# Softmax share as the exponential of score minus log of the running sum, with the low parts moved one step on and half of the value product moved to ScalarE and GpSimd

### What does this kernel compute?

```python
xn = (x - mean(x)) / sqrt(var(x) + 1e-5)            # over the features
h = layer_norm(xn) * gamma + beta
keys = h @ Wk.T + bk
values = h @ Wv.T + bv
key_att = keys @ Wka.T + bka
e = exp(key_att / sqrt(256))
share = e / cumsum(e, axis=1)                        # over the tokens
attn = cumsum(share * keys, axis=1) * values
ffn = dequantise(quantise(xn)) @ dequantise(quantise(w)).T + bias   # blocks of 32, scaled
out = x + attn + ffn
```

### What was edited?

The share is no longer made by two multiplications. VectorE now computes scaled score minus the log of the sum, straight from the score's PSUM bank into `sums` (`subtract_log`), and ScalarE takes the exponential of that with the score's bias into `w` (`share`). GpSimd multiplies the keys by it once, and its second product (`divide`) is gone. The score's bank is held until `subtract_log` has read it. The low parts of `z` and `d` move from the step in which the high part was made to the start of GpSimd's following step. The upper half of the product with the values leaves VectorE: ScalarE copies the value product with its bias from PSUM to the new buffer `val1`, and GpSimd multiplies it by the pooled keys. The orders on all four engines change. In the diff, the semaphores' declarations and the special steps 0 and 1 are left out; GpSimd's step 1 becomes the same as the later ones.

```diff
...
+        val1 = sb("val1", [P, 2, S])
...
                 def turn_back(pair):
                     if runs(n, -2):
-                        wait(pe, attn_done, 2 * (n - 2) + 2)
+                        wait(pe, attn0_done, n - 1)
+                        wait(pe, attn1_done, n - 1)
...
-                        wait(pe, w_done, 2 * (n - 1) + 1 + h)
+                        wait(pe, diff_done, 2 * (n - 1) + 1 + h)
                         product(G[2 * h], ATT, h, z_turned[:, k % Z_RING], att_done)
...
                         if h == 0 and k > 1:
-                            wait(pe, attn_done, 2 * (n - 2) + 2)
+                            wait(pe, val1_done, n - 1)
...
                         if h == 0:
-                            wait(pe, attn_done, 2 * (n - 2) + 1)
+                            wait(pe, attn0_done, n - 1)
                             if k == 1:
                                 pe.wait_ge(zlo_first, 4)
                         elif runs(n, 0):
                             wait(pe, keys_done, 2 * n + 1)
                         else:
-                            wait(pe, attn_done, 2 * (n - 2) + 2)
+                            wait(pe, val1_done, n - 1)
...
                 if 2 <= k < B:
                     score(0)
+                    turn_back(0)
+                    turn_back(1)
+                    score(1)
                     key(0)
-                    score(1)
-                    if k == 2:
-                        key(1)
-                        turn_back(0)
-                    else:
-                        turn_back(0)
-                        key(1)
-                    turn_back(1)
+                    key(1)
                     value(0)
                     value(1)
                     feed(0)
...
-                        wait(act, kw_done, n - 1)
+                        wait(act, pin_done, n - 1)
...
+                def take_value():
+                    if runs(n, -1):
+                        wait(act, val_done, 2 * (n - 1) + 2)
+                        wait(act, attn1_done, n - 2)
+                        act.activation(val1[:, (k - 1) % 2], G[1][:], ACT.Identity, bias=val_bias[:, 1:2]).then_inc(val1_done, 1)
+
                 def log_sum(h):
                     if runs(n, 0):
                         wait(act, sum_done, 2 * n + 1 + h)
                         act.activation(sums[:, k % 2, h], sums[:, k % 2, h], ACT.Ln).then_inc(lns_done, 1)
 
-                def inv_sum(h):
+                def share(h):
                     if runs(n, 0):
-                        wait(act, lns_done, 2 * n + 1 + h)
-                        act.activation(sums[:, k % 2, h], sums[:, k % 2, h], ACT.Exp, scale=-1.0).then_inc(inv_done, 1)
+                        wait(act, diff_done, 2 * n + 1 + h)
+                        act.activation(w[:, k % 2, h], sums[:, k % 2, h], ACT.Exp, bias=att_bias[:, h:h + 1]).then_inc(share_done, 1)
...
-                if k > 1:
-                    weight(0)
-                    normalise(0)
-                    normalise(1)
-                    take_keys(0)
-                    d_high()
-                    weight(1)
-                    log_sum(0)
-                    inv_sum(0)
-                    take_keys(1)
-                    log_sum(1)
-                    inv_sum(1)
...
+                if k > 1:
+                    d_high()
+                    weight(0)
+                    normalise(0)
+                    normalise(1)
+                    log_sum(0)
+                    weight(1)
+                    guess()
+                    take_keys(0)
+                    share(0)
+                    normalise(2)
+                    log_sum(1)
+                    take_keys(1)
+                    share(1)
+                    normalise(3)
+                    take_value()
+                    z_high()
...
                 def weigh_keys():
                     if runs(n, 0):
-                        wait(pool, w_done, 2 * n + 2)
                         wait(pool, keys_done, 2 * n + 2)
-                        pool.tensor_tensor(keys[:, i], keys[:, i], w[:, i], ALU.mult).then_inc(kw_done, 1)
-
-                def divide():
-                    if runs(n, 0):
-                        wait(pool, kw_done, n + 1)
-                        wait(pool, inv_done, 2 * n + 2)
-                        pool.tensor_tensor(keys[:, i], keys[:, i], sums[:, i], ALU.mult).then_inc(pin_done, 1)
+                        wait(pool, share_done, 2 * n + 2)
+                        pool.tensor_tensor(keys[:, i], keys[:, i], w[:, i], ALU.mult).then_inc(pin_done, 1)
+
+                def attend():
+                    if runs(n, -1):
+                        j = (k - 1) % 2
+                        wait(pool, bt_done, 2 * (n - 3) + 2)
+                        wait(pool, pooled_done, 2 * (n - 1) + 2)
+                        wait(pool, val1_done, n)
+                        pool.tensor_tensor(attn[:, j, 1], val1[:, j], pooled[:, j, 1], ALU.mult).then_inc(attn1_done, 1)
...
+                if k > 0:
+                    z_low(1)
                     d_low(0)
-                if k == 1:
-                    z_low(1)
-                    dequantise(0)
-                    weigh_keys()
-                    divide()
-                    quantise(1)
-                    d_low(0)
-                    dequantise(1)
-                    z_low()
-                    d_low(1)
-                if k > 1:
                     quantise()
                     dequantise()
-                    d_low()
                     weigh_keys()
-                    divide()
-                    z_low()
+                    attend()
...
-                        wait(dve, pin_done, n - 1)
+                        wait(dve, share_done, 2 * (n - 2) + 1 + h)
...
+                def subtract_log(h):
+                    if runs(n, 0):
+                        wait(dve, lns_done, 2 * n + 1 + h)
+                        dve.scalar_tensor_tensor(sums[:, k % 2, h], G[2 * h][:], att_scale[:, h:h + 1], sums[:, k % 2, h],
+                                                 ALU.mult, ALU.subtract).then_inc(diff_done, 1)
...
                         wait(dve, pin_done, n + 1)
+                        if h == 1:
+                            wait(dve, attn1_done, n - 1)
...
-                def attend(h):
+                def attend():
                     if runs(n, -1):
                         i = (k - 1) % 2
-                        wait(dve, val_done, 2 * (n - 1) + 1 + h)
-                        wait(dve, pooled_done, 2 * (n - 1) + 1 + h)
+                        wait(dve, val_done, 2 * (n - 1) + 1)
+                        wait(dve, pooled_done, 2 * (n - 1) + 1)
                         wait(dve, bt_done, 2 * (n - 3) + 2)
-                        dve.scalar_tensor_tensor(attn[:, i, h], (T if h == 0 else G[1])[:], val_bias[:, h:h + 1], pooled[:, i, h],
-                                                 ALU.add, ALU.mult).then_inc(attn_done, 1)
+                        dve.scalar_tensor_tensor(attn[:, i, 0], T[:], val_bias[:, 0:1], pooled[:, i, 0],
+                                                 ALU.add, ALU.mult).then_inc(attn0_done, 1)
...
-                if 1 < k < B:
-                    refine(4, 1)
-                    tile_stats()
-                    sum_weights(0)
-                    tile_mean_var()
-                    finish(0)
-                    sum_weights(1)
-                    finish(1)
-                    attend(0)
-                    attend(1)
-                    block_max()
...
+                if 1 < k < B:
+                    tile_stats()
+                    sum_weights(0)
+                    finish(0)
+                    tile_mean_var()
+                    subtract_log(0)
+                    sum_weights(1)
+                    radicand(0)
+                    finish(1)
+                    radicand(1)
+                    subtract_log(1)
+                    halve()
+                    attend()
+                    block_max()
+                    block_scale(0)
+                    refine(0)
+                    block_scale(1)
+                    refine(1)
+                    block_scale(2)
+                    refine(2)
                     pool_keys(0)
-                    refine(1)
+                    refine(3)
                     pool_keys(1)
-                    refine(2)
-                    refine(3)
-                if k == 1:
-                    radicand(0)
-                    radicand(1)
-                    halve()
-                    refine(0)
-                    refine(1)
-                    refine(2)
-                    refine(3)
+                    refine(4)
...
```

More of the change, by code:

```diff
@@ L231, in build @@
         lns_done = sem("lns_done")
-        inv_done = sem("inv_done")
+        diff_done = sem("diff_done")
+        share_done = sem("share_done")
         keys_done = sem("keys_done")
-        kw_done = sem("kw_done")
         pin_done = sem("pin_done")
```

(150 more changed lines are left out.)

### What does the profiler show before the change?

How to read it: one execution, slowest core, us unless ns; L and a number is a source line. 1 busy time by engine, 2 the same in 40 slices (tenths; PEclk the granted TensorE clock), 3 DMA queues, 4 the chain that set the end, 5 groups by cost and what they waited for, 6 DMA issues and landing times. The chain is left out here.

```text
span 511.1 us, 7626 instructions
## 1 busy us (share of the span) xinstructions
PE 416.1 (81%) x2293; PEld 236.9 (46%) x2293; DVE 369.3 (72%) x771; ACT 299.1 (59%) x479; POOL 417.7 (82%) x215
## 2 busy tenths in 40 slices
PE   4883759988977989879879889797879889777995
PEld 2541425544544545445444445454445445444463
DVE  3889757687767787877777687767777876565664
ACT  3375265557765565676755566775655577765540
POOL 4488788898888888988888889888888988888851
PEclk9996969998999999989999999899999989999999
DMA  5805196555666555556665555566645344557442
GB/s 166 276 1 110 37 238 145 124 133 134 153 164 164 130 133 133 132 134 159 164 164 123 129 135 133 136 164 164 160 86 124 94 96 100 125 123 124 83 124 82
DMA packets 165395, 67.75 MB, mean 133 GB/s; under 512 B 131200, under 2 KB 165376, under 8 KB 165376
## 3 DMA queue, kind: packets, MB, share of 16 engines
q1 hardware_dynamic: 165376, 67.52, 55.3%
HBM read 18.22 MB, written 16.78 MB: 68 GB/s over the span
## 5 line engine op out<-in xcount | busy, mean ns | idle before, releaser
L445 PE MATMUL product<-z_turned,w_hi 128*128 128x512 f16 x320 | 126.1, 394 | 17.5 <-ACT keys L649 16.0
L446 PE MATMUL product<-z_turned,w_hi 128*128 128x512 f16 x320 | 125.6, 393 | 0.0
L1064 DVE TENSOR_TENSOR_SCAN sums<-w,zero_bank 128x512 f32<-128x512 f32 x64 | 77.9, 1217 | 65.3 <-ACT w L642 60.9
L447 PE MATMUL product<-z_turned,w_lo 128*128 128x512 f16 x320 | 124.8, 390 | 0.0
L598 ACT ACTIVATE d_parts<-xd 128x1024 f16<-128x1024 f32 x32 | 33.8, 1056 | 132.1 <-POOL xd L828 132.1
L834 POOL TENSOR_TENSOR d_parts<-xd,d_parts 128x1024 f16<-128x1024 f32 x32 | 68.1, 2129 | 36.3 <-ACT d_parts L598 36.3
L1069 DVE TENSOR_TENSOR_SCAN pooled<-keys,zero_bank 128x512 f32<-128x512 f32 x64 | 75.2, 1209 | 28.9 <-POOL keys L852 28.5
L846 POOL TENSOR_TENSOR keys<-keys,w 128x1024 f32<-128x1024 f32 x32 | 75.7, 2364 | 18.7 <-ACT keys L649 18.7
L852 POOL TENSOR_TENSOR keys<-keys,sums 128x1024 f32<-128x1024 f32 x32 | 75.4, 2357 | 2.5
L457 PE MATMUL result_bank<-bias_rows,ones 128*128 128x512 bf16 x64 | 25.2, 393 | 62.6 <-DVE xs L1084 62.6
L465 PE MATMUL result_bank<-w_lo,d_turned 128*128 128x256 f16 x256 | 74.0, 289 | 0.0
(11 more groups left out here) (108 smaller groups left out, 647.8 us busy)
## 6 DMA issues: line engine op xcount, KB each, us to landing
xs<-in_L_attn_hidden_states SPq DMA_DIRECT2D x32, 512.0 KB, 4.3
result<-xs SPq DMA_DIRECT2D x31, 512.0 KB, 3.0
d_turned<-d_parts SPq DMA_TRANSPOSE x32, 4.8
result<-xs SPq DMA_DIRECT2D x2, 256.0 KB, 2.2
z_turned<-z_parts SPq DMA_TRANSPOSE x30, 4.4
wka_nat<-in_L_attn_Wka SPq DMA_DIRECT2D x1, 256.0 KB, 2.7
w_nat<-in_L_attn_Wk SPq DMA_DIRECT2D x1, 256.0 KB, 3.0
w_nat<-in_L_ffn_weight SPq DMA_DIRECT2D x1, 256.0 KB, 5.0
```

The costliest lines, as they stand in the source:

```text
L445: pe.matmul(bank[:], w_hi[m][:, f, rows], turned[:, 0, :, f], start=(f == 0), stop=False)
L446: pe.matmul(bank[:], w_hi[m][:, f, rows], turned[:, 1, :, f], start=False, stop=False)
L447: last = pe.matmul(bank[:], w_lo[m][:, f, rows], turned[:, 0, :, f], start=False, stop=(f == H - 1))
L1064: dve.tensor_tensor_scan(sums[:, k % 2, h], w[:, k % 2, h], zeros, 0.0, ALU.add, ALU.add).then_inc(sum_done, 1)
```

### How long did it take before?

| | before |
|---|---|
| median of 3 runs | 514.21 us (513.66 to 514.64) |
| the profiled execution's own time | 512.9 us |
| its span in the trace | 511.1 us |
| GpSimd (POOL) busy | 417.7 us, 82% |
| TensorE (PE) busy | 416.1 us, 81% |
| VectorE (DVE) busy | 369.3 us, 72% |
| ScalarE (ACT) busy | 299.1 us, 59% |
| mean granted TensorE clock | 0.957 of full |

### Did it help?

New time over old: 0.9217, so faster.

| | before | after |
|---|---|---|
| median | 514.07 us (513.66 to 514.64) | 473.70 us (473.30 to 474.65) |
| span of the profiled execution | 511.1 us | 471.9 us |
| GpSimd (POOL) busy | 417.7 us, 82% | 380.2 us, 81% |
| TensorE (PE) busy | 416.1 us, 81% | 404.0 us, 86% |
| VectorE (DVE) busy | 369.3 us, 72% | 388.8 us, 82% |

Each side has 4 runs. The ratio of after to before is 0.9217, with a 95% interval of 0.92 to 0.9233: faster by 40.4 us. The granted clock is the same on both sides, so it explains nothing here.

The account below looks back on a forecast made before the run. GpSimd's 14.68 us step was taken as the limit, with VectorE next at 12.4 us plus about 1 us of waits, taken as 13.6; 1.08 us less over some 30 steps is 32 us, giving 482 us (466 to 498, 8 in 10).

Parts of the forecast that it names:

- GpSimd sets the pace of the step in the kernel before: Repeated steps before the change: GpSimd's six operations, about 12.8 us, plus waits of 1.29 and 0.45 us, make 14.68 us.
- The second key product saves 2.36 us, its replacement costs 1.18, and the wait of 1.29 goes: GpSimd's step: one key product replaced by a half-width product, wait for d's high part gone; about 11.6 us needed.
- VectorE's chain takes over, with 13.6 us a step: Changed kernel's step: VectorE's score, exponential, running sum, log, subtraction, share; 13.4 to 13.7 us expected, 13.6 taken.
- 12.4 us of VectorE's work with gaps: VectorE's step after the change: about 11.8 us of work, 12.4 us with the gaps between instructions.
- about 1 us of waits in every step: VectorE's step after the change: about 1 us waiting for the second log and the block maxima.
- a little more in every fourth: VectorE's waits slightly longer in every fourth step, where ScalarE's estimate of the root waits for VectorE; no size given.
- the two waits it named: VectorE's waits for the second log and for the block maxima's tile, finished by ScalarE after the second share; about 1 us.
- TensorE's wait for the result banks goes: TensorE's step: at 12.2 us it lies below VectorE's, and its bank wait disappears because turning back comes early.
- The first and last steps hardly move: Start and end of the kernel: almost no change; the 32 us gain comes from some 30 steps.
- The value product leaves VectorE, which is the next limit: VectorE's step: loses one value product of 0.74 us, gains two subtractions near 0.72 us each, about 11.8 us of work.
- The way to a slower kernel, each hand-over between VectorE and ScalarE costing VectorE another 1.5 us: VectorE's chain with ScalarE binds: step 15.1 us, kernel about 527 us; chance of slower 0.08.

### Why the time was right and the reason only in part

**What made the kernel faster is the move of the two parts of d, and nothing else of the change has to be there for it.** Here d is the dequantised tile, of which ScalarE makes a high part and GpSimd then a low part. In the kernel before, ScalarE copied the high part in the middle of its step and stood still for up to 5.5 us until GpSimd had dequantised that very tile; GpSimd then waited 1.29 us for the copy. Moving these two parts alone to the next step took the kernel from 513.7 to 462.35 us. The whole change but for the move of the low parts of d and z left it at 513.17 us. The full change measured 473.70 us, where 482 was forecast.

**GpSimd sets the pace of the step in the kernel before: right.** The step was 14.68 us, which is 12.8 us of work and the waits for ScalarE. With the waits gone and all six operations kept, GpSimd ran them back to back in 12.85 us and was busy 51.07 of 52 us.

The Trainium skill, in "Perfetto Trace Analysis", section "Optimization Strategy", says to take the gaps of the most contended engine and find the semaphore behind each. The trace agrees: GpSimd was busiest, at 82%, and its 1.29 us gap in every step led to ScalarE's copy. The same section says that a gap which repeats can mean too few buffers; here it was the order of ScalarE's and GpSimd's programs, as the two parts of d moved alone needed no new buffer and took the gap away.

**The second key product saves 2.36 us, its replacement costs 1.18, and the wait of 1.29 goes: the terms were right, their roles were not.** The half product took 1.26 us. But the prediction put the missing product first and the wait beside it. Without the move the kernel gained nothing by the missing product: ScalarE's copy in the middle of the step delayed VectorE by 1.35 us although GpSimd had less to do, a plain step took 14.11 us, only 0.57 less than before, and the long step of every fourth sequence, 16.38 us, took that back. With the move the missing product was worth little outside the last steps, since VectorE's chain (running sum, ScalarE's log, subtraction, ScalarE's share, GpSimd's key product, and back to VectorE) gives a plain step of 12.78 us where GpSimd with both products gives 12.85. This is the step of the prediction that failed: it never asked what the end of the waits alone would bring, which could be estimated from the kernel before, as 14.68 less 1.29 and 0.45 us is 12.94.

**VectorE's chain takes over, with 13.6 us a step: right in the mean, partly by luck.** Over 24 steps, from the fourth quantise at 67.4 us, the mean was 13.61 us (326.5 us in all). The prediction had 12.4 us of VectorE's work with gaps, about 1 us of waits in every step and "a little more in every fourth". In a plain step the two waits it named were 0.32 and 0.62 us, close to its 1 us. But with a third of 0.25 us, for its own statistics, they leave 11.6 us for work and gaps, so the 12.4 was 0.8 too large, and the steps that are not long take 12.75 to 13.14 us. Every fourth step takes 15.45, some 2.7 us more, since ScalarE's estimate of the reciprocal roots waits 2.20 us for VectorE ahead of all that VectorE waits for; this was left almost out of the sum. The two errors cancel in the mean. With this estimate moved behind the last normalised part, the kernel took 458.28 us; its place cost 15.4 us of what the change could have brought.

**TensorE's wait for the result banks goes: right, but another came.** TensorE had waited up to 2 us for VectorE to empty them. In the changed kernel it waits 0.91 us in a step for GpSimd's half value product before it turns back. This cost nothing: with the product back on VectorE that wait was gone, TensorE waited 0.93 us for ScalarE's copy of the keys, and the time was the same.

**The first and last steps hardly move: wrong.** The starts are even: the fourth quantise begins at 67.2 us before and 67.4 after. At the end VectorE has no more statistics to make, and the four last steps between quantises take 11.82, 11.69, 11.71 and 11.67 us, against 14.56 before, 11 us less in all. GpSimd runs back to back there, and with both key products it could not be under 12.85 us, so here its smaller load does count. It is not alone: with the value product back on VectorE, GpSimd had 1.26 us less to do and waited 1.23 us in each of the last three of these steps, which took 11.7 us all the same. The 24 earlier steps gave about 25 us (14.66 less 13.61, times 24), the last four 11 and the tail after the last quantise 2.9, which makes the 39 us by which the two traces differ; the forecast had 32 for the whole kernel.

**The value product leaves VectorE, which is the next limit: right on paper, worth nothing.** Put back on VectorE, the kernel took 473.48 us. Its 0.74 us fill a wait of 0.62 for the normalised tile.

**The way to a slower kernel, each hand-over between VectorE and ScalarE costing VectorE another 1.5 us: it did not happen in plain steps.** In every fourth step VectorE did wait 2.85 us for ScalarE, but for the estimate queued ahead of its log and not for the hand-overs.

In sum, from 513.7 us: the parts of d moved give 51.4 us. The rest of the change on top takes back 11 us: the estimate's new place costs 15.4, and the other 4 us in its favour match the last four steps, 11.7 instead of 12.85 us each, 4.5 us. What the change would bring with the estimate moved but the low parts in their old place was not run. The 15.4 us suggest that the new way to the share would then gain something, as an estimate, so "gained nothing" holds for the change as it was made.

### What carries over to other kernels?

Take the waits of the busiest engine in a step first, and price their removal alone before pricing any work taken off it. An engine with much idle time can still hold the step, if its program stops in the middle for something late while work that others need is queued behind it: ScalarE was busy 59% and stood still for such a copy for up to 5.5 us in a step. Put what waits for a late producer at the start of the next step, or behind the work that others wait for, and look at the rare steps by themselves, since one wait in every fourth step cost 15.4 us.

### What did the runs show of the hardware?

GpSimd's time for a product of 128x1024 float32 depended on its operands: 2.36 us for two different tiles in place, and 1.90 us for one tile given as both inputs with the result elsewhere. The run doesn't tell which of the differences matters. The Trainium skill, in "GPSIMD Engine Reference", section "3.1 Elementwise — side-by-side cycle accounting", gives 4497 ns for a two-input add of 2048 float32 elements; half of that, an estimate of 2.25 us for 1024, is near the 2.36 us of the key product.

GpSimd ran six operations of about 2.1 us back to back over whole steps, while TensorE, VectorE and ScalarE were busier than before (48.74, 44.40 and 37.66 us of 52 us with the low parts alone moved, against 43.09, 39.40 and 32.62). The key product took 2.37 us in both kernels, and the subtraction for the low part of d 2.12 and 2.13. No contention shows between the engines in these rows.
